# GpSimd's weight splits in pieces of 512 columns, and TensorE's attention loop written out

### What does this kernel compute?

```python
x1 = ln(x) * (1 + scale1) + shift1                    # shifts, scales, gates from cond @ ada_w
q, k, v = split(x1 @ qkv_w + qkv_b)                   # 16 heads of 128
attn = softmax(q @ k.T * 128 ** -0.5) @ v
c = x + gate1 * (attn @ out_w + out_b)
c = c + gate2 * (gelu((ln(c) * (1 + scale2) + shift2) @ ffn_w1 + b1) @ ffn_w2 + b2)
# mixture of experts: 16 experts of 176, the top 4 of each token, and a shared expert of 704
routed = sum over the top 4 of comb * (silu(c @ w_gate) * (c @ w_up)) @ w_down
out = x + routed + sigmoid(c @ sh_gate_w) * ((silu(c @ sh_gate) * (c @ sh_up)) @ sh_down)
```

### What was edited?

The splits that go through `split` are done in pieces of 512 columns, each with its high half, a wait for it, and its low half, instead of one pair of instructions over all columns (512, 1,536 or 2,048). The semaphore counts that go with it change. The low half of each of GpSimd's four experts is taken in four instructions of 304 columns instead of one of 1,216. TensorE's `Fori` over three trips becomes a Python loop, so that its instructions are written out three times with constant waits; the loops on VectorE, ScalarE, SyncE and GpSimd stay.

```diff
+        PIECE = 512
+
         def split(eng, halves, whole, done, own):
-            halve(eng, flat(halves[:, 0]), flat(halves[:, 1]), flat(whole), done, own)
+            hi, lo, whole = flat(halves[:, 0]), flat(halves[:, 1]), flat(whole)
+            for first in range(0, whole.shape[1], PIECE):
+                part = slice(first, first + PIECE)
+                eng.tensor_tensor(hi[:, part], whole[:, part], ones[:, 0:1].to_broadcast([P, PIECE]), ALU.mult)\
+                    .then_inc(s_pool_step, 1)
+                eng.wait_ge(s_pool_step, own + first // PIECE)
+                last = eng.tensor_tensor(lo[:, part], whole[:, part], hi[:, part].bitcast(f32), ALU.subtract)
+            last.then_inc(done, 1)
...
             split(pool, wqkv_hl[:, 1], raw_qkv[1], s_wqkv_split, own + 1)
-            split(pool, wo_hl[:, 1], raw_o[1], s_wo_split, own + 2)
-            own += 2
+            split(pool, wo_hl[:, 1], raw_o[1], s_wo_split, own + 4)
+            own += 4
...
             def low_expert(e):
                 pool.wait_ge(s_we_high, HIGH_ORDER.index(e) + 1)
-                hi, lo, whole = expert(e, 0), expert(e, 1), we_raw[e][:, :]
-                pool.tensor_tensor(lo, whole, hi.bitcast(f32), ALU.subtract).then_inc(s_we_split_p, 1)
+                hi, lo, whole = expert(e, 0), expert(e, 1), we_raw[e]
+                for first in range(0, EW, EW // 4):
+                    part = slice(first, first + EW // 4)
+                    last = pool.tensor_tensor(lo[:, part], whole[:, part], hi[:, part].bitcast(f32), ALU.subtract)
+                last.then_inc(s_we_split_p, 1)
...
             pe.wait_ge(s_mod_low, KD * TG)
-            with pe.Fori(0, NHG // 2 - 1) as it:
+
+            for it in range(NHG // 2 - 1):
                 for j in range(1, BODY + 1):
                     second_half(it, j, True)
                     first_half(it, j + 1, True)
```

More of the change, by code:

```diff
@@ L617, in _ @@
                     pool.wait_ge(s_proj, 48 * it + (24 * r - 24))
-                    split(pool, wqkv_hl[:, r], raw_qkv[r], s_wqkv_split, 4 * it + (own - 4 + 2 * r + 1))
+                    split(pool, wqkv_hl[:, r], raw_qkv[r], s_wqkv_split, 8 * it + (own - 8 + 4 * r + 1))
                     pool.wait_ge(s_outproj, 16 * it + (8 * r - 8))
-                    split(pool, wo_hl[:, r], raw_o[r], s_wo_split, 4 * it + (own - 4 + 2 * r + 2))
-            own += 4 * (NHG // 2 - 1)
+                    split(pool, wo_hl[:, r], raw_o[r], s_wo_split, 8 * it + (own - 8 + 4 * r + 4))
+            own += 8 * (NHG // 2 - 1)
             pool.wait_ge(s_w1_loaded, 16)
@@ L624, in _ @@
             pool.wait_ge(s_w2_loaded, 16)
-            split(pool, w2_hl, raw_w2, s_w12_split, own + 2)
-            own += 2
+            split(pool, w2_hl, raw_w2, s_w12_split, own + 5)
+            own += 8
             def split_shared(first, last, own):
```

### Where does the old version spend its time?

How to read it: one execution, slowest core, us unless ns; L and a number is a source line. 1 busy time by engine, 2 the same in 40 slices (tenths; PEclk the granted TensorE clock), 3 DMA queues, 4 the chain that set the end, 5 groups by cost and what they waited for, 6 DMA issues and landing times.

```text
span 916.4 us, 17374 instructions
## 1 busy us (share of the span) xinstructions
PE 891.5 (97%) x5590; PEld 795.9 (87%) x5590; DVE 583.4 (64%) x1381; ACT 495.1 (54%) x1379; POOL 271.1 (30%) x218
## 2 busy tenths in 40 slices
PE   8989999999999999999899999999999999999997
PEld 6878898989898889888798877888888899999887
DVE  6765554645445454555745666887678877776888
ACT  3635454454545455444445555675565767766832
POOL 3030300302104003024300026167774444444400
PEclk9999999999999999999999999999999999999999
DMA  6999999701001010012000030053847444446392
GB/s 204 333 287 249 288 271 275 194 1 52 1 2 51 3 52 1 1 52 94 24 1 1 24 132 22 24 167 129 297 176 247 121 123 124 126 130 228 129 302 92
DMA packets 81283, 115.23 MB, mean 126 GB/s; under 512 B 6953, under 2 KB 69806, under 8 KB 80944
## 3 DMA queue, kind: packets, MB, share of 16 engines
q1 hardware_dynamic: 38144, 55.80, 19.1%
q10 hardware_dynamic: 36192, 41.12, 17.6%
q0 software_dynamic: 6864, 17.19, 5.2%
HBM read 54.35 MB, written 59.60 MB: 124 GB/s over the span
## 4 chain that ended last, share of the span: by engine, by line
PE 86%; DVE 8%; ACT 2%; issue 2%; DMA 0%; POOL 0%; SPq 0%; DVEq 0%; ACTq 0%
PE bank L1552 50%; PE bank L1956 7%; PE bank L1659 6%; PE bank L1638 6%; PE bank L1647 3%; PE bank L1912 3%; PE bank L1972 3%; PE bank L1976 2%; PE bank L1937 2%; DVE work L1058 1%; DVE hid_area L989 1%; PE bank L1963 1%; PE bank L1964 1%; PE bank L1569 1%; PE bank L1560 1%
## 5 line engine op out<-in xcount | busy, mean ns | idle before, releaser
L989 DVE TENSOR_TENSOR hid_area<-bank,hid_area 112x128 fp32r<-112x128 f32 (+3 forms) x321 | 136.1, 424 | 134.7 <-ACT hid_area L736 108.1
L1552 PE MATMUL bank<-tok_area,arena_a 128*128 128x512 f32 x762 | 205.9, 406 | 0.8 <-issue 0.8
L1552 PEld LDWEIGHTS bank<-tok_area,arena_a 128*128 128x128 f32 x762 | 137.5, 191 | 26.1 <-issue 1.6
L719 ACT ACTIVATE work<-bank,negm 128x128 f32<-128x128 f32 x256 | 90.5, 368 | 98.4 <-DVE negm L1051 98.3
L712 ACT ACTIVATE work<-bank,bqk_sb 128x512 f32<-128x512 f32 x128 | 88.3, 690 | 70.0 <-PE bank L1552 67.4
L1552 PE MATMUL bank<-arena_a,tok_area 128*128 128x256 f32 x768 | 108.2, 291 | 0.0
L653 POOL DMA_INDIRECT ys<-y_ring,dest x79 | 79.7, 1009 | 88.0 <-ACT y_ring L896 84.6
L435 POOL TENSOR_TENSOR arena_a<-raw,fixed 128x1536 fp32r<-128x1536 f32 x7 | 19.2, 2747 | 289.9 <-DMA bv_sb<-in_bv 289.9
L1956 PE MATMUL bank<-wE,hid_area 128*128 x474 | 95.7, 337 | 3.5 <-DVE hid_area L989 3.0
L1552 PEld LDWEIGHTS bank<-arena_a,tok_area 128*128 128x128 f32 x768 | 96.6, 192 | 0.0
L1552 PE MATMUL bank<-hid_area,x_area 128*128 128x512 f32 x384 | 96.1, 399 | 0.0
(11 more groups left out here) (191 smaller groups left out, 1586.1 us busy)
## 6 DMA issues: line engine op xcount, KB each, us to landing
hs<-h_even ACTq DMA_DIRECT2D x1, 36448.0 KB, 158.3
work<-hs SPq DMA_DIRECT2D x79, 134.0 KB, 2.4
we_raw<-in_we SPq DMA_DIRECT2D x16, 608.0 KB, 8.7
y_all<-ys SPq DMA_DIRECT2D x8, 1024.0 KB, 11.6
raw<-in_wqkv SPq DMA_DIRECT2D x8, 768.0 KB, 5.3
work<-in_x SPq DMA_DIRECT2D x4, 512.0 KB, 5.9
acc<-h_even SPq DMA_DIRECT2D x1, 2048.0 KB, 19.3
raw<-in_w SPq DMA_DIRECT2D x2, 1024.0 KB, 5.8
```

Source lines behind the costliest of these rows:

```text
L719: last = nc.scalar.activation(probs[:, m, i], SC_BANK[m][:, i * T:i * T + T], ACT.Exp, bias=negm[:, m, i:i + 1], scale=SCALE, accum_out=rs ...
L989: return nc.vector.tensor_tensor(target, whole, high.bitcast(f32), ALU.subtract)
L1552: last = nc.tensor.matmul(out_ap, stationary(s), moving(m), start=start and i == 0, stop=stop and i == len(PARTS) - 1)
```

### What were the times without the change?

| what | value |
|---|---|
| median of 3 runs | 913.47 us (913.34 to 914.88) |
| the profiled execution's own time, its span | 918.21 us, 916.4 us |
| TensorE matmul busy | 891.5 us, 97% of the span |
| VectorE busy | 583.4 us, 64% |
| ScalarE busy | 495.1 us, 54% |
| GpSimd busy | 271.1 us, 30% |
| chain that ended last, by engine | PE 86%, DVE 8%, ACT 2%, issue 2% |
| L1058 on VectorE, 64 of them: shortest, median, longest | 0.691, 0.692, 3.967 us |

### Did it help?

The edit saved 0.58% of the run time.

Runs of the two kernels side by side gave 909.48 us after (5 runs, 908.49 to 910.66) and 914.62 us before (5 runs, 913.34 to 915.15). The ratio is 0.9942, with a 95% interval of 0.9927 to 0.9956: a gain of 5.1 us by the medians, of 4.0 to 6.7 us by the interval. The traced executions differ by more: spans of 916.4 and 908.9 us, 7.5 us.

What follows compares the result with a forecast made beforehand. TensorE was taken as the bound, busy in nearly every microsecond of the attention. The terms 3.35 + 1.9 + 3.2 + 0.8 + 0.5 = 9.7 us, less 1.2, gave 8.5 us, so 905.0 us, range 902.5 to 909.0.

Steps and rivals of the forecast that it cites:

- the mechanism: VectorE's negm and scaling wait until GpSimd's current instruction ends; 512-column pieces hold each about 1 us, not 2.4 and 3.2.
- the first split's wait: At GpSimd's 1,536-column split, TensorE stood idle 3.35 us waiting for VectorE's softmax scaling; pieces should remove this.
- the low clock after it: TensorE's half clock for about 3.8 us after that idle, costing some 1.9 us; should go with the wait.
- The wait at the FFN weights: At the split of the FFN weights, with 4.6 us instructions, the same wait of about 3.2 us should go.
- three short waits: TensorE's three short waits for the softmax scaling (L1058) may stay; no gain counted.
- The loop: TensorE's loop written out loses its two idle moments without a releaser, 0.8 us together.
- nothing later absorbs it: The summed gain should reach the kernel's end in full, since TensorE stays the bound.
- The experts' quarters: Late in the kernel, the experts' low halves in quarters may give back 0.5 us.
- The deduction of 1.2 us: Taken off the 9.7 us sum for delays that the pieces still cause.
- the way to a slower kernel: Longer GpSimd splits lock VectorE out at every gap, costing 0.5 us per split now free: 917 us; slower's chance 0.04.
- some 20%: Extra GpSimd time per split from cutting it into pieces, for which GpSimd has slack.

### Why was the prediction wrong?

The forecast was 905.0 us, a gain of 8.5 us; measured was 909.48 us, a gain of 5.1 us. The direction and the mechanism were right, and the size was not.

**The main cause of the gain** is that GpSimd's splits of the two feed-forward weight matrices no longer hold up VectorE's softmax scaling, for which TensorE waits. With these two splits alone in pieces, the kernel ran at 0.9943 of before, against 0.9942 for the full change; with them alone left whole, it ran at 0.9984. In all four traces with these splits whole TensorE waited 3.17 to 7.71 us there, and in the four with pieces not at all (no idle time above 0.15 us).

**The mechanism** was told right, as far as it went. When the negm (L1051, which scales the row maxima) or the scaling (L1058) comes while an instruction of GpSimd's splits runs, it ends only after that one: the negm of 0.17 us took 4.62 us beside a GpSimd instruction of 4.61 us. Beside the feed-forward splits the longest scaling took 1.5 us with pieces of 512 columns, 2.89 us with 1,024 and 4.99 us with 2,048. Not every instruction is held: in the kernel before, the maximum (L1048), which reads only PSUM, took its usual 0.69 us in the middle of GpSimd's 4.60 us, and the reciprocal 0.16 us in the middle of the next subtraction.

```profile
431.30 4.60 POOL L437 TENSOR_TENSOR arena_b<-raw,arena_b 128x2048 fp32r<-128x2048 f32 x1
...
432.81 0.69 DVE L1048 TENSOR_REDUCE rmax<-bank 128x4 f32<-128x512 f32 x1 [1.38 <-PE bank L1638]
```

The Trainium skill, "SBUF — State Buffer", section "Who interferes with whom", states that VectorE and GpSimd share one pair of SBUF ports, and that a VectorE instruction with two SBUF inputs contends with a GpSimd instruction that reads SBUF, one in a 2-port mode with any, while `tensor_reduce` doesn't. By that rule the scaling would be held up and the maximum not, and these traces agree, with the numbers above.

What the prediction didn't say is when such a hold reaches TensorE. In all eight traces TensorE waited for the scaling for over 3 us only where the negm (2.38 us or more) and the scaling right behind it (3.92 us or more) were both held up. With one of the two held alone, a negm of up to 2.7 us or a scaling of up to 3.7 us, it waited at most 0.7 us and mostly not at all. The later splits of the heads' weights hold up one of the two in every trace in which they are whole, and there they cost TensorE at most 0.4 us.

**The step that failed** is the one that took the first split's wait and the low clock after it, 3.35 + 1.9 us, into the sum as though every execution had them. The traced execution did have them, 5.1 us together against the trace of after, but it alone. The first split, of the next heads' weights near 53 us, starts when its load lands; there it began 0.24 us before the negm, which took 2.53 us, and the scaling behind it then took 3.92 us. In the four other traces with that split whole (the kernel before once more, and those with only the loop or only the feed-forward pieces of 512 or 1,024 changed) the negm was over when the split began, and TensorE was busy without a gap from 50 to 70 us. The profile had a sign of it: the traced execution took 918.21 us, 4.7 us above the median of 913.47. A wait that only the slower execution has is not in the median.

**The wait at the FFN weights**, forecast as about 3.2 us, was under-sized. The first wait went as forecast, with 3.4 us between the traces of before and after, but the scaling after it was held up too, 3.68 us, and what the forecast had left among the "three short waits" that may stay gave 0.9 us more there. In three of the four traces with whole FFN splits the clock moreover fell to half after the wait (0.50 from 437 to 440 us in the repeated trace of before). With only these splits in pieces, the traced gain between 431 and 442 us was 6.2 us, and over seven runs 5.2 us (0.57% of 914). Two errors, one up and one down, met in the sum.

**The loop** was forecast to bring 0.8 us, and its idle moments of 0.3 and 0.5 us are gone; in the traces TensorE gains 1.0 to 1.4 us there. By itself it brought no gain that can be told from the spread (ratio 0.9997, 0.9972 to 1.0022). In its traced execution the negm came 0.01 us after the start of GpSimd's subtraction in place of 0.12 us before it, and TensorE's wait grew from 3.27 to 7.71 us. So with whole feed-forward splits "nothing later absorbs it" didn't hold in this execution; how often that happens is not shown.

**The experts' quarters** were to give back 0.5 us. They lengthened what they touch: the chain of five small VectorE instructions was held up at three places and took 3.03 us; with whole instructions it was held up once and took 2.18 to 2.54 us. Whether the kernel's time feels this is not shown: with whole low halves it ran at 0.9927 (0.9903 to 0.9952) of before, with quarters at 0.9942 (0.9927 to 0.9956).

**The deduction of 1.2 us** for delays that the pieces still cause found nothing to pay for in the softmax: no wait was left there beyond the 1.1 us in two that also stood before, and the way to a slower kernel that the prediction named, small waits at every split, didn't appear. GpSimd's splits took 12 to 13% longer in pieces (2.32 us for 512 columns, 6.19 whole for 1,536, 8.20 for 2,048), where the forecast had some 20%. What also moved the traced pair is chance: after spent 6.8 us at half clock near 30 us where before spent 3.4, worth 1.6 us; the kernel after without the quarters had 3.4 again, and the second trace of before none.

What stays open is how much the heads' pieces bring. With the loop and the quarters they are worth 1.5 us (ratio 0.9984, 0.9968 to 0.9999), and they weren't run alone. They take away the chance of the first split's wait, 5.1 us with its clock in one trace of five; that would be 1 us on average, an estimate from few traces. It may come more rarely: of the 13 runs with only the feed-forward splits in pieces, in which it could still come, none took over 2.9 us more than the median of its kernel.

### What carries over to other kernels?

A long GpSimd instruction costs nothing by being long, but by what VectorE needs while it runs. Look for the places where two instructions in a row on the path are held up. Cut only until the hold fits into the slack of the engine that waits (here pieces of 1,024 were as good as 512). Beside a chain of small VectorE instructions that depend on each other, cutting held the chain up more often here (3.0 us in place of 2.2 to 2.5), though no effect on the time was shown. Before a wait goes into a sum, ask whether its start hangs on a load's landing, and whether the traced execution is slower than the median: if so, part of what it shows may not be in the median.

### What did the runs show of the hardware?

- A VectorE instruction of 128x4 elements was held as long as a large one: 4.62 us in place of 0.17.
- The order at the start decided, within 0.1 us: a negm that started 0.03 to 0.12 us before GpSimd's subtraction passed in 0.17 us (three traces), one that came 0.01 us after it took 4.62 us.
- Between two GpSimd instructions that follow within 0.1 us, the waiting scaling got in, and the GpSimd instruction behind it was the one that stretched: 4.88 us in place of 4.60 with 2,048 columns, and 1.49 in place of 1.04 with 512.
- GpSimd's multiplication took 1.04, 1.90, 2.75 and 3.60 us for 512, 1,024, 1,536 and 2,048 columns, so by these figures a piece costs some 0.2 us by itself (an estimate); all pieces together made GpSimd 9 us busier.
- After an idle time of 3.2 to 3.4 us TensorE's granted clock fell to half (1.2 GHz) in three cases and stayed full (2.4 GHz) in one. In two of them, with the same idle time of 3.17 us, it did the one and the other.
